# Layer phase of a decoder block: the second batch follows by an uneven lag, in one hand-laid order per layer

**Profile.** How to read it: one execution, slowest core, us unless ns; L and a number is a source line. 1 busy time by engine, 2 the same in 40 slices (tenths; PEclk the granted TensorE clock), 3 DMA queues, 4 the chain that set the end, 5 groups by cost and what they waited for, 6 DMA issues and landing times.

```text
span 107.3 us, 1956 instructions; the slowest of 8 cores (103.9 to 107.3 us)
## 1 busy us (share of the span) xinstructions
PE 87.3 (81%) x641; PEld 63.6 (59%) x641; DVE 60.9 (57%) x210; ACT 62.5 (58%) x220; POOL 33.6 (31%) x89
## 2 busy tenths in 40 slices
PE   5999998888988888888597997796796689798720
PEld 3477976576676766767255735554554469497710
DVE  1154367666776667764467439728928905517662
ACT  3605276466775667545049829959958983545510
POOL 6462234156241444333800001400500501652510
PEclk9999999999999999999999999999999999999997
DMA  1378999600000000000000000000000000000001
GB/s 23 131 218 196 250 256 272 269 9 9 3 0 0 0 0 0 6 0 0 0 0 0 6 0 0 0 3 3 0 6 0 0 0 0 0 0 6 0 0 49
DMA packets 1894, 4.60 MB, mean 43 GB/s; under 512 B 214, under 2 KB 860, under 8 KB 1884
## 3 DMA queue, kind: packets, MB, share of 16 engines
q1 hardware_dynamic: 1728, 4.21, 14.1%
q10 hardware_dynamic: 156, 0.27, 0.8%
HBM read 4.34 MB, written 0.13 MB: 42 GB/s over the span
## 4 chain that ended last, share of the span: by engine, by line
PE 55%; DVE 21%; ACT 11%; issue 5%; POOL 3%; DMA 3%; DVEq 0%; POOLq 0%
PE psum L807 18%; PE psum L804 8%; PE psum L855 5%; ACT ek L633 4%; PE psum L960 4%; PE psum L979 4%; DVE hT L418 4%; DMA own<-in_own 3%; ACT prob L728 3%; DVE nkmax L423 3%; PE psum L988 3%; POOL rstd L349 3%; PE psum L812 3%; PE psum L1023 3%; DVE stats L497 2%
## 5 line engine op out<-in xcount | busy, mean ns | idle before, releaser
L728 ACT ACTIVATE prob<-psum,negmax 128x128 f32<-128x128 f32 x64 | 17.3, 399 | 4.7 <-DVE negmax L512 4.5
L349 POOL TENSOR_TENSOR rstd<-mv,minus_half 128x1 f32<-128x1 f32 x9 | 5.0, 552 | 34.0 <-DVE mv L499 34.0
L512 DVE TENSOR_REDUCE negmax<-psum 128x4 f32<-128x512 f32 x16 | 10.3, 677 | 9.3 <-PE psum L960 9.3
L812 PE MATMUL psum<-fill 128*128 128x256 bf16 x67 | 12.1, 334 | 1.5 <-DVE fill L386 1.2
L275 POOL TENSOR_TENSOR rstd<-var,minus_half 128x1 f32<-128x1 f32 x12 | 6.6, 550 | 19.0 <-DVE var L403 19.0
L633 ACT ACTIVATE ek<-psum,nkmax 128x128 f32<-128x128 f32 x12 | 4.4, 368 | 13.5 <-DVE nkmax L423 13.5
L966 PE MATMUL psum<-ident,prob 128*128 128x128 f32 x64 | 9.9, 278 | 1.2 <-ACT prob L728 1.1
L812 PEld LDWEIGHTS psum<-fill 128*128 128x128 bf16 x67 | 7.7, 118 | 4.8 <-DVE fill L386 1.2
L966 PEld LDWEIGHTS psum<-ident,prob 128*128 128x128 f32 x64 | 7.2, 141 | 2.7 <-ACT prob L728 2.7
L418 DVE TENSOR_SCALAR hT<-psum,own 128x128 f32<-128x128 f32 x12 | 4.9, 410 | 6.7 <-PE psum L804 6.7
L807 PE MATMUL psum<-w_layer,hT 128*128 128x128 f32 x24 | 6.2, 342 | 2.8 <-DVE hT L418 2.8
(11 more groups left out here) (132 smaller groups left out, 199.4 us busy)
## 6 DMA issues: line engine op xcount, KB each, us to landing
w<-in_w SPq DMA_DIRECT2D x2, 512.0 KB, 13.7
row<-in_rows SPq DMA_DIRECT2D x1, 896.0 KB, 12.8
w_layer<-in_w_layer SPq DMA_DIRECT2D x1, 768.0 KB, 9.2
w_layer<-in_w_layer SPq DMA_DIRECT2D x2, 256.0 KB, 4.1
w_att<-in_w_att SPq DMA_DIRECT2D x1, 512.0 KB, 10.5
w_layer<-in_w_layer ACTq DMA_DIRECT2D x1, 256.0 KB, 3.5
context<-in_context SPq DMA_DIRECT2D x1, 128.0 KB, 4.0
out<-result SPq DMA_DIRECT2D x2, 64.0 KB, 1.6
```

Of the source, the lines that this page charges most:

```text
L349: pool.tensor_tensor(m.rstd2[b][:, :], m.mv[b][:, 1:2], m.minus_half[:, :], ALU.pow).then_inc(s.rstd2_done[b], 1)
L512: dve.tensor_reduce(m.negmax[b][:, HS * r:HS * r + HS], m.banks[b][:, r, :].rearrange("p (j n) -> p j n", j=HS), AX.X, ALU.max, negate=Tru ...
L728: last = act.activation(m.prob[b][:, h, :], m.banks[b][:, r, P * j:P * j + P], ACT.Exp, bias=m.negmax[b][:, h:h + 1])
L812: pe.matmul(m.banks[b][:, bank, 2 * P:], m.fill[:, 0:P], m.fill[:, 0:2 * P], start=True, stop=True)
```

**Old kernel.**

- time, median of 3 runs: 106.18 us (106.12 to 106.64)
- profiled execution, slowest core (3): span 107.3 us
- the other seven cores: spans 103.9 to 104.7 us
- PE busy, matmuls: 87.3 us (81%)
- PE busy, weight loads: 63.6 us (59%)
- DVE busy: 60.9 us (57%)
- ACT busy: 62.5 us (58%)
- POOL busy: 33.6 us (31%)
- chain that ended last: PE 55%, DVE 21%, ACT 11%, issue 5%, POOL 3%, DMA 3%

**Computes.**

```python
for l in range(6):
    residual = x
    h = layernorm(x) * gamma[l] + beta[l]
    q, k, v = split(h @ w_qkv[l])
    q = softmax(q, axis=tokens)
    k = softmax(k, axis=features)
    context = einsum('bic,bjc->bij', k, v)
    out = einsum('bic,bij->bjc', q, context)
    x = out @ w_out[l] + b_out[l] + residual
x = layernorm(x0 + x)      # x0: the input
# then x = layernorm(x + decoder(x, ctx)); x = layernorm(x + ffn(x))
```

**Modification.**

`half_steps()` goes, and each engine gets one order for a layer, written out with the batch numbers. The amount of layer work is unchanged. On TensorE the keys, queries and values of a batch now come together, then the other batch's outcome; the bias product of batch 0 stands ahead of its keys product, that of batch 1 behind its keys transpose. The last layer's input product has a function of its own (`first_again`). The ten filler products of the first layer stand in two groups, six and four. The orders on VectorE, ScalarE and GpSimd follow, and the centring of the next output weights moves with them. The program up to the first layer and the attentions stay as they were.

```diff
--- before.py
+++ after.py
@@ -202,20 +202,6 @@
 T_SELF, T_CROSS, T_FFN, T_MOE = range(4)
-def half_steps():
-
-
-
-
-    steps = []
-    for k in range(2 * DEPTH + 2):
-        first = (k % 2, k // 2)
-        second = ((k - 1) % 2, (k - 1) // 2) if 1 <= k <= 2 * DEPTH else None
-        steps.append((k, first, second))
-    return steps
-
-
-
 CONTEXT_T, CONTEXT_K, CONTEXT_V = 2, 3, 4
@@ -311,31 +297,39 @@
     for b in range(B):
         pool.tensor_scalar(m.x_first[b][:, :], m.xin[:, b, :], m.mv[b][:, 0:1], None, ALU.subtract).then_inc(s.first_ready, 1)
-    centred_weights(0)
-    for k, first, second in half_steps():
-        if k % 2 and k // 2 + 1 < DEPTH:
-            centred_weights(k // 2 + 1)
-        if first[1]:
-            power(*first)
+    def context_part(k):
+
         for b in range(B):
             j = k - (2 * CONTEXT_K + 1 + b)
             if 0 <= j < HS:
                 context_heads(b, j)
             if j == HS:
                 context_values(b)
-        if k < 4:
-            value_columns(k // 2, k % 2)
-        if k == 4:
+
+    centred_weights(0)
+    for l in range(DEPTH):
+        if l:
+            power(0, l)
+        context_part(2 * l)
+        if l < 2:
+            value_columns(l, 0)
+        if l == 2:
             identity_half()
-        if k == 5:
-            causal_mask()
-        if k == 4:
             pool.wait_ge(s.own_in, 16)
             pool.tensor_scalar(m.bq_scaled[:, :], m.col[:, C_BQ:C_BQ + 2], SCALE, None, ALU.mult).then_inc(s.bq_scaled_set, 1)
-        if k == 2 * DEPTH - 1:
-            pool.tensor_tensor(m.shift[:, 0, :], m.row[:, R_BT, :], m.row[:, 4 + R_BO, :], ALU.add).then_inc(s.shift_set, 1)
-        if k == 2 * DEPTH:
-            pool.tensor_tensor(m.shift[:, 1, :], m.row[:, 4 + R_BT, :], m.row[:, R_B2, :], ALU.add).then_inc(s.shift_set, 1)
+        if l:
+            power(1, l)
+            centred_weights(l)
+        context_part(2 * l + 1)
+        if l < 2:
+            value_columns(l, 1)
+        if l == 2:
+            causal_mask()
+    pool.tensor_tensor(m.shift[:, 0, :], m.row[:, R_BT, :], m.row[:, 4 + R_BO, :], ALU.add).then_inc(s.shift_set, 1)
+    power(0, DEPTH)
+    power(1, DEPTH)
+    context_part(2 * DEPTH)
+    pool.tensor_tensor(m.shift[:, 1, :], m.row[:, 4 + R_BT, :], m.row[:, R_B2, :], ALU.add).then_inc(s.shift_set, 1)
     for b in range(B):
@@ -467,30 +461,41 @@
     dve.bn_stats(m.x_stats[1][:, 0:6], m.xin[:, 1, :]).then_inc(s.x_stats_done[1], 1)
     dve.wait_ge(s.x_stats_done[1], 1)
     dve.bn_aggr(m.mv[1][:, :], m.x_stats[1][:, :]).then_inc(s.x_aggr_done, 1)
-    for k, first, second in half_steps():
-        if second:
-            kmax(*second)
-        if first[1]:
-            moments(*first)
-        if second:
-            qmax(*second)
-        if first[1]:
-            variance(*first)
-        if second:
-            values(*second)
-        if first == (1, DEPTH):
-            project_keys(0)
-        if second:
-            queries_reciprocal(*second)
-            keys_reciprocal(*second)
-        if first[1]:
-            norm(*first)
-        if first[1] < DEPTH:
-            features(*first)
-        if k == 0:
-            norm(1, 0)
-        if second:
-            weighted_queries(*second)
+    features(0, 0)
+    norm(1, 0)
+    for l in range(DEPTH):
+        if l:
+            moments(0, l)
+            variance(0, l)
+            queries_reciprocal(1, l - 1)
+            keys_reciprocal(1, l - 1)
+            norm(0, l)
+            weighted_queries(1, l - 1)
+            features(0, l)
+            moments(1, l)
+            variance(1, l)
+        kmax(0, l)
+        qmax(0, l)
+        values(0, l)
+        if l:
+            norm(1, l)
+        keys_reciprocal(0, l)
+        queries_reciprocal(0, l)
+        features(1, l)
+        weighted_queries(0, l)
+        kmax(1, l)
+        qmax(1, l)
+        values(1, l)
+    moments(0, DEPTH)
+    variance(0, DEPTH)
+    queries_reciprocal(1, DEPTH - 1)
+    keys_reciprocal(1, DEPTH - 1)
+    norm(0, DEPTH)
+    weighted_queries(1, DEPTH - 1)
+    moments(1, DEPTH)
+    variance(1, DEPTH)
+    project_keys(0)
+    norm(1, DEPTH)
     def norm_moments(b, n, src):
@@ -692,20 +697,28 @@
     act.activation(m.b_outc[:, :], m.b_out[:, :], ACT.Copy, scale=-1.0 / P, accum_out=m.b_mean[:, :]).then_inc(s.b_moments, 1)
     act.wait_ge(s.b_moments, 1)
     act.activation(m.b_outc[:, :], m.b_out[:, :], ACT.Identity, bias=m.b_mean[:, :]).then_inc(s.b_outc_set, 1)
-    for k, first, second in half_steps():
-        if second:
-            keys_exponential(*second)
-            queries_exponential(*second)
-            keys(*second)
-            scaled_weights(*second)
-            mix(*second)
-        context(*first)
-        if k == 1:
-            act.wait_ge(s.w_second_in, 16)
-            weight_centers(1)
-        if k % 2 == 0 and 2 <= k < 2 * DEPTH - 2:
-            act.wait_ge(s.w_third_in if k == 2 else s.w_layers_in, 16)
-            weight_centers(k // 2 + 1)
+    def next_weight_centers(l):
+
+        act.wait_ge((s.w_second_in, s.w_third_in)[l - 1] if l < 3 else s.w_layers_in, 16)
+        weight_centers(l)
+
+    for l in range(DEPTH):
+        keys_exponential(0, l)
+        queries_exponential(0, l)
+        keys(0, l)
+        scaled_weights(0, l)
+        context(1, l)
+        mix(0, l)
+        if l == 0:
+            next_weight_centers(1)
+        keys_exponential(1, l)
+        queries_exponential(1, l)
+        keys(1, l)
+        scaled_weights(1, l)
+        mix(1, l)
+        context(0, l + 1)
+        if 1 <= l < DEPTH - 1:
+            next_weight_centers(l + 1)
     def features(b, t, norm=None):
@@ -850,9 +863,11 @@
             pe.wait_ge(s.first_ready, b + 1)
             pe.wait_ge(s.b_outc_set, 1)
             pe.wait_ge(s.pick_set, 2)
-        if l in (0, DEPTH - 1):
-            pe.matmul(tile(b, 0), m.ident[:, :], m.x_first[b][:, :], start=l == 0, stop=False, skip_group_check=True)
+            pe.matmul(tile(b, 0), m.ident[:, :], m.x_first[b][:, :], start=True, stop=False, skip_group_check=True)
         pe.matmul(tile(b, 0), m.pick[:, l, :], m.b_outc[:, :], start=False, stop=False, skip_group_check=True)
+
+    def first_again(b):
+        pe.matmul(tile(b, 0), m.ident[:, :], m.x_first[b][:, :], start=False, stop=False, skip_group_check=True)
     def keys(b, l):
         pe.wait_ge(s.ek_ready[b], l + 1)
@@ -902,39 +917,42 @@
         multiply(b, 2, m.w_att[:, A_K, :], m.xT[b][:, :], s.aK_done)
         multiply(b, 3, m.xT[b][:, :], m.w_att[:, A_V, :], s.aV_done)
-    for k, first, second in half_steps()[:-1]:
-        attend = first[1] == DEPTH
-        if second:
-            keys(*second)
-        context(*first)
-        keep_warm(first[0], 3, 0)
-        if second:
-            residual(*second)
-            mix(*second)
-        if attend:
-            attention_features(first[0], SELF)
+    for l in range(DEPTH):
+        features(0, l)
+        if l:
+            outcome(1, l - 1)
+            residual(0, l)
         else:
-            features(*first)
-        if k == 0:
-            keep_warm(first[0], 3, 2)
-            keep_warm(first[0], 3, 4)
-        if second:
-            queries(*second)
-        if k == 1:
-            keep_warm(first[0], 3, 3)
-            keep_warm(first[0], 3, 1)
-        if attend:
-            attention_queries(first[0], SELF)
-        else:
-            project_keys(*first)
-        if second:
-            outcome(*second)
-        if attend:
-            attention_keys_values(first[0])
-        else:
-            project_queries(*first)
-        if not attend:
-            project_values(*first)
+            keep_warm(0, 3, 6)
+        project_keys(0, l)
+        project_queries(0, l)
+        project_values(0, l)
+        if l == DEPTH - 1:
+            first_again(0)
+        context(1, l)
+        keys(0, l)
+        features(1, l)
+        if l == 0:
+            residual(0, 0)
+        mix(0, l)
+        queries(0, l)
+        if l == 0:
+            keep_warm(1, 3, 4)
+        project_keys(1, l)
+        project_queries(1, l)
+        project_values(1, l)
+        outcome(0, l)
+        context(0, l + 1)
+        keys(1, l)
+        if l == DEPTH - 1:
+            first_again(1)
+        residual(1, l)
+        mix(1, l)
+        queries(1, l)
+    attention_features(0, SELF)
+    outcome(1, DEPTH - 1)
+    attention_queries(0, SELF)
+    attention_keys_values(0)
     def score_bases(b, t):
```

**After the run.** Change in run time: +1.0%.

| | before | after |
|---|---|---|
| median time | 106.21 us (106.12 to 106.64, 4 runs) | 107.34 us (107.02 to 107.63, 4 runs) |
| ratio | | 1.010 (95% interval 1.007 to 1.013) |
| core spans of the profiled execution | 103.9 to 104.7 us, one of 107.3 | 103.7 to 104.3 us on five cores, 105.2 to 105.5 on three |

The change makes the kernel 1% slower. The profiles put a trap in the reader's way: the slowest core shown before had 107.3 us, the one after has 105.5. Cores are therefore compared here one by one.

A forecast was written before the change was run, and what follows sets the result against it. The prediction took a loop of short dependent steps to bound the layers, unchanged in sum (6.65 against 6.66 us). From 106.18, minus 0.6, minus 0.4, plus 0.3 gave 105.5 us, with 104.3 to 106.6 in 8 of 10 cases.

The forecast's parts named there:

- a longer loop, of 6.85 us a layer: Layer phase: both batches' chains wait for one another in the fixed order; 106.8 us, slower; chance of slower 0.18.
- a loop over both batches of 6.65 us a layer: Layer phase: longest loop crosses both batches, 6.65 us against 6.66; five layers give nothing beyond plus or minus 0.5 us.
- From batch 1's outcome to batch 0's keys product: Layer loop: outcome and bias product ahead of the next keys product, an estimated 0.22 and 0.41 us.
- From the weighted queries to the outcome: Layer loop: 1.02 us before, an estimated 0.85 when the copy no longer queues behind the other batch's features.
- the keys product to the weighted queries: Layer loop, once per batch: 2.54 us before, about 2.46 without the other batch's transpose just ahead.
- from batch 0's last keys product to its last transpose: End of layers: batch 0 no longer waits for the loop, so its last transpose comes perhaps 0.4 us earlier.
- from there to the first mask product: After batch 0's last transpose: 3.46 us becomes an estimated 2.85, minus 0.6, with batch 1 closer behind.
- +0.3 us: First layer: about 0.3 us more, as batch 1's values and queries precede batch 0's outcome while TensorE's passes are slow.
- -0.7: Whole kernel: from 106.18 us, minus 0.6, minus 0.4 at the end, plus 0.3 at the start, to 105.5.

**Why the prediction was wrong.**

**The main cause.** The prediction was 105.5 us, faster; measured were 107.34 us, 1% slower. The step that failed: it summed chains of instructions at one speed of TensorE, and so put what the new order does to the clock at nothing. In the kernel after, the granted clock falls from full level (2.4 GHz) to half (1.2 GHz) for about 3.4 us on some cores in every execution (in the profiled ones mostly near 16 or 41 us), and such a core is 1.3 us slower. On one chip 33 of 80 cores over ten executions had it (a mean granted clock of 0.984 or less), with a median span of 105.1 us against 103.8 for the rest, and the slowest core was one of them each time. In 25 executions of the kernel before on that chip no core of 200 had it. With filler products in TensorE's waits in layers 1 to 5, and nothing else changed, no core of 80 had it, and the time went from 107.37 to 106.48 us, with before at 106.29. That is the main cause, shown by taking it away. The only way to a slower end that the prediction named was a longer loop, of 6.85 us a layer; on a core without a fall the layer took 6.69. Its 106.8 us for that case does not follow from its own terms either: five layers at 0.19 us more, 1.0 us less at the end and 0.3 more at the start make 106.4.

**What in the order brings the falls: not shown.** From layer 1 on the even lag repeats one pattern every 3.3 us: 16 passes, one bias product (it adds the row b_out, with 6 rows of operand instead of 128), and its weight loads wait at most 0.5 us. The uneven lag bunches the passes. The weight loads of core 1 of the kernel after in the stretch ahead of its fall at 16.7 us:

```profile
13.50 0.30 PEld L890 LDWEIGHTS psum<-qw,mix 128*128 128x128 f32 x2 [0.47 <-issue]
13.92 0.29 PEld L867 LDWEIGHTS psum<-b_outc,pick 6*128 6x128 f32 x2
14.34 0.30 PEld L820 LDWEIGHTS psum<-w_layer,hT 128*128 128x128 f32 x2
14.55 0.53 PEld L820 LDWEIGHTS psum<-hT,w_layer 128*128 128x128 f32 x4
15.70 0.14 PEld L817 LDWEIGHTS psum<-ident,ek 128*128 128x128 f32 x1 [0.62 <-ACT ek L638]
15.91 0.14 PEld L817 LDWEIGHTS psum<-ident,xn 128*128 128x128 f32 x1
16.41 0.30 PEld L820 LDWEIGHTS psum<-vT,ekT 128*128 128x128 f32 x2 [0.36 <-issue]
16.68 0.50 PEld L820 LDWEIGHTS psum<-w_scaled,eqT 128*128 128x128 f32 x2
```

From the outcome at 13.50 to the mix at 16.41 and its two passes there are 14 passes, two of them of a bias product, and waits of 0.47, 0.62 and 0.36 us. Ahead of the falls near 41 us there were also 14 passes in 3.40 us, four of them of bias products, which the new order puts 2.1 us apart (3.3 before). With the bias product of batch 0 moved back behind the keys transpose, falls were fewer, 12 of 80 cores instead of 33. But three cores of its profile still fell near 16 us, with a single bias product in the stretch and a wait of 0.77 us on the one looked at; and with one bias product left out of layer 1 falls were as frequent as with it (17 of 40 cores). The Trainium skill's page "TensorE: Matmul & The Clock Gate", section "A second HAM failure mode: psum-queue depth-cycling", tells of another kernel, in which frequent short idle times between groups of products make the clock swing between its two levels. With that the trace agrees in part: in the kernel after the clock fell behind waits of 0.3 to 0.6 us. The number of passes alone is not the reason: the kernel before without the bias products of its first two layers has 14 passes per half layer there, and it showed no fall and 105.96 us. Nor is the stretch ahead enough by itself. Core 3 of the kernel after has the rows above within 0.01 us, from 13.51 to 16.42, with the same waits, and its clock stayed at full level (its load at 16.69 took 0.30 us, against 0.50 on core 1). Why one core falls and another, with the same rows, doesn't stays open, and so does which part of the order, the waits or the bias products, makes a fall possible.

**Layers: right in sum, in part by luck.** The forecast was a loop over both batches of 6.65 us a layer, against 6.66, so nothing gained between the keys products of layers 1 and 5. On a core without a fall they took 26.74 us instead of 26.68, 6.69 a layer. But its terms were off and cancelled. From batch 1's outcome to batch 0's keys product I had 0.22 + 0.41 = 0.63 us; it is 0.84, since the bias product starts 0.42 us after the outcome, not 0.22; with that product moved elsewhere the keys product still started 0.38 us after the outcome. From the weighted queries to the outcome I had 0.85; between layers 4 and 5 it is 0.93 (38.77 to 39.70). Against that, the keys product to the weighted queries, which stands in the loop once for each batch, is 2.34 us (40.54 to 42.88), not 2.46.

**End: right.** With batch 1 closer behind I forecast 0.4 us less from batch 0's last keys product to its last transpose, and 0.6 less from there to the first mask product. On core 0, without a fall, they were 0.43 and 0.54.

**Start: mis-sized, with half of the reason missing.** I expected +0.3 us because values and queries of batch 1 now precede batch 0's outcome while TensorE is slow there; the slow passes were read from the one core of before that ran the first layer at half pace. On core 0, which has no fall, the passes are at full pace, and the start costs 0.73 us (7.25 to 7.98). The later outcome is there (10.21 instead of 9.93 us), and batch 0's next transpose comes 0.20 us later (12.36 instead of 12.16). The larger part was left out: the keys product of layer 1 came 0.88 us after that transpose and now comes 1.44 us after it, behind batch 1's outcome and the bias product.

**The sum.** +0.73 + 0.06 - 0.43 - 0.54 = -0.18 us on a core without a fall, where I had -0.7. Even without the clock the time would have been near 106.0 us, an estimate (106.18 less 0.18), and not 105.5.

**What to carry to other kernels.**

Before changing an order, lay the passes and the waits of TensorE out over time, before and after: here an even stream kept the clock on 200 of 200 cores, and the same work in another order lost it on 33 of 80. With eight cores the metric takes the unlucky one. Look at the clock and span of every core before comparing traces, and test the suspicion with fillers in the waits: they are cheap, and they separate the clock from the dependencies. A gain at the end of a phase (1.0 us here) is easily given back at its start (0.7 us here) if one batch must wait for the other from the first layer on. The fillers and the bias product in its old place were not run together.

**What the hardware showed that I had not expected.**

- A fall came without a long idle time. On core 1 of the kernel after the matmul row was 57% to 100% busy in each of the three windows of one microsecond ahead of it. Every fall in the profiles of that kernel, nine on eight cores, lasted 3.4 us. It cost the layer around it 1.1 us (core 1 of the kernel after: 7.89 us from layer 1's to layer 2's features of batch 0, against 6.80 on core 0).
- The weight loads next to a product with 6 rows of operand lie further apart. After an ordinary two-pass product the next load starts 0.22 us later; a bias product's load starts 0.42 us after the input product ahead of it, and the mix 0.42 us after the bias product (core 0 of the kernel after, layer 0: 7.83, 8.25, 8.67 us, with no wait shown).
- The granted clock in the profile does not tell all. Core 3 of the profiled execution of before had a granted clock of 1.00 in all windows from 5 to 15 us, yet there the loads of two passes took 0.55 us instead of 0.30, up to 12.8 us; from the first features to those of layer 1 it took 9.56 us against 6.79 on core 0. Cores that are long without a fall in the record are not what the change brought: they stand in three of the 25 executions of the kernel before on one chip (105.6 to 106.1 us, mean clock 0.997 or more), and in one of 14 of the kernel after (105.8 us at 1.00, there the slowest core). Whether they too ran at half pace is not known.
